# Narrow attention pieces that share PSUM bank pairs in a two-layer attention and expert kernel

## The chip, the cores and the metric

The kernel runs on one core of a Trainium2 chip. The metric is the device time of one execution in microseconds; the time before is the median of three runs. One further execution was taken with the hardware profiler, and all rows below come from it.

## The reference

The program computes two layers over 4 sequences of 1024 tokens of width 128. Each layer adds an attention and a mixture of 8 experts (two per token) to its input; both read the same normalised input. The change touches the attention of layer 1 alone. It has 16 heads of width 64 that share one latent:

```
latent = einsum('btc,rc->btr', hidden_states, basis_w)
lt = einsum('btr,hrs->bhts', latent, head_mats)
att = einsum('bhts,bus->bhtu', lt, latent) * (1.0 / sqrt(64))
att = where(causal, att, -inf)
att = softmax(att, axis=-1)
y = att @ v
```

## The kernel before

The attention of layer 1 works through 16 groups, q = 0 to 15: a group is one sequence and four heads, taken as two head pairs m = 0, 1. Two heads of 64 rows share the 128 rows of the matrix engine, so each score matmul comes as two halves, one per head, that write two neighbouring PSUM banks of 512 columns. The 1024 queries of a group are two halves c of 512. For each c the key tiles j of 128 are walked (those after the queries are skipped), so tiles on the diagonal leave narrower pieces: 512, 384, 256 and 128 queries. `SLOTS` lists these pieces: slots x = 0 to 3 are c = 0, with widths 512, 384, 256, 128; slots 4 to 7 are full pieces of c = 1, slots 8 to 11 its diagonal pieces, again 512 to 128 wide.

The softmax needs each query's maximum first. `BLOCKS` lists the pieces for that, of the same widths in the same slots, but for the next group: TensorE forms a rough product and VectorE reduces it (`tensor_reduce`, L1412). In `prepare_shift` VectorE makes the shift out of the maxima, `turn_shift` (L1195) turns it on TensorE, a DMA lays it out, and the score matmuls add it.

So in a slot TensorE does, in this order: scores of head pair 0 (`scores`, L1213, on the diagonal a mask, L1219), a maxima piece of the next group (`block`, L1179, mask L1185), the values of the slot before (`values`, L1235, four heads side by side, added up in banks 6 and 7), scores of head pair 1, and a second maxima piece. ScalarE takes the exp of each score piece out of PSUM (`exps`, L1339). `small_uses` puts the rarer work between slots: `latent_heads` (L1163, L1164), whose result ScalarE copies (L1327) and GpSimd splits, the turned shift, and the transposes of a finished group's output (`turn_out`, L1246).

Every one of these pieces, apart from the values, is a "use" of a ring of three pairs of banks: `banks_of` gives pair `PLACE[use] % 3`. `wait_for_banks` makes a use wait until the use three before it has been read: by the exp if it was a score piece (semaphore `exp1_done`), by VectorE's reduce if it was a maxima piece (`aux_free`). The order of uses is the order of the program text; each engine works through its own in order.

Group 0 has a prologue (its maxima) that runs, like group 0 itself, while GpSimd scatters the tokens of layer 1 to their experts by indirect DMAs (L343). Then all engines do the experts of layer 1 (L495 is the first step on each tile of expert rows), and then groups 1 to 15 follow. The last group has no maxima pieces. `COMBINES` spreads the gathering of the expert rows over the groups on VectorE (L1455, L1460).

Of the kernel before, what the change touches and what calls it, by code (L numbers as in the profile page):

```python
# [25 lines left out]
ALU = mybir.AluOpType  # L26
# [3 lines left out]
P = 128  # L30
# [52 lines left out]
def two_layers(nc, a, out):  # L83
    with ExitStack() as ctx:
# [912 lines left out]
        def combine(dve, l, m, k, tiles):  # L997
# [9 lines left out]
            for t in range(tiles):  # L1007
# [15 lines left out]
        SLOTS = [(0, j, P * j, 512 - P * j) for j in range(4)] + [(1, j, max(512, P * j), min(512, SEQ - P * j)) for j in range(TB)]  # L1023
        NS = len(SLOTS)
        BLOCKS = [(3, 0), (2, 0), (1, 0), (0, 0), (4, 0), (5, 0), (6, 0), (7, 0), (7, 1), (6, 1), (5, 1), (4, 1)]
        PROLOGUE = ([("latent", 0, 0)] + [("block", 0, x, m) for x in range(4) for m in range(2)]
                    + [("shift", 0, 0), ("latent", 0, 1)] + [("block", 0, x, m) for x in range(4, NS) for m in range(2)]
                    + [("shift", 0, 1), ("latent", 1, 0)])

        def small_uses(q, x):  # L1030

            return ([("latent", q + 1, 1)] if x == 0 and q + 1 < NG else []) + \
                   ([("shift", q, 1)] if x == 0 and q > 0 else []) + \
                   ([("output", q - 1)] if x == 3 and q > 0 else []) + \
                   ([("shift", q + 1, 0)] if x == 4 and q + 1 < NG else []) + \
                   ([("latent", q + 2, 0)] if x == 7 and q + 2 < NG else [])

        def all_uses():
            yield from PROLOGUE
            for q in range(NG):  # L1040
                for x in range(NS):
                    for m in range(2):
                        yield "score", q, x, m
                        if q + 1 < NG:
                            yield "block", q + 1, x, m
                    yield from small_uses(q, x)
            yield "output", NG - 1
# [87 lines left out]
        def attention1_pe(pe):  # L1135
# [31 lines left out]
            def block(q, x, m):  # L1167
                use = ("block", q, x, m)
                wait_for_banks(use)
                i, c = BLOCKS[x]  # L1170
                if x in (0, 4) and m == 0:
                    wait_for_latent(q, i // 4, False)
                b, _ = group_of(q)
                first, _ = banks_of(use)
                width = min(512, (i + 1) * P - 512 * c)
                own = (i + 1) * P - 512 * c <= 512
                halves = [slice(64 * half, 64 * half + 64) for half in range(2)]
                for half, rows in enumerate(halves):
                    mm = pe.matmul(PS[:, first + half, 0:width], lt_hi[rows, q % 2, i // 4, m, (i % 4) * P:(i % 4 + 1) * P],  # L1179
                                   lat_hi[rows, b * SEQ + c * 512:b * SEQ + c * 512 + width], start=True, stop=not own)  # L1180
                if own:
                    for x2 in range(2):
                        for half, rows in enumerate(halves):
                            skip = 64 if half != x2 else 0
                            mm = pe.matmul(PS[:, first + half, width - P + skip:width], ident16[x2][rows, :],  # L1185
                                           query_mask[x2][rows, skip:], start=False, stop=(x2 == 1))
# [12 lines left out]
            def scores(q, x, m):  # L1199
                use = ("score", q, x, m)  # L1200
                wait_for_banks(use)
                c, j, lo, width = SLOTS[x]
                if x in (0, 4) and m == 0:
# [4 lines left out]
                keys, queries = slice(b * SEQ + j * P, b * SEQ + (j + 1) * P), slice(lo - 512 * c, lo - 512 * c + width)  # L1208
                own = lo == j * P
                halves = [slice(64 * half, 64 * half + 64) for half in range(2)]  # L1210
                for n, (left, right) in enumerate(((lat_hi, lt_hi), (lat_hi, lt_lo), (lat_lo, lt_hi), (shift_unit, shift_rows))):
                    for half, rows in enumerate(halves):
                        mm = pe.matmul(PS[:, first + half, 0:width], left[rows, keys] if n < 3 else left[rows, :],  # L1213
                                       right[rows, q % 2, c, m, queries], start=(n == 0), stop=(n == 3 and not own))
                if own:
                    for x2 in range(2):
                        for half, rows in enumerate(halves):
                            cols = P if half != x2 else 64
                            mm = pe.matmul(PS[:, first + half, 0:cols], ident16[x2][rows, :], key_mask[x2][rows, 0:cols],  # L1219
                                           start=False, stop=(x2 == 1))  # L1220
                mm.then_inc(score_done, 1)

            def values(q, x):
                c, j, lo, width = SLOTS[x]
                pe.wait_ge(exp1_done, COUNT["score", q, x, 1])
                if j == 0:
                    if q == 0 and c == 0:
# [4 lines left out]
                for h in range(HG):  # L1232

                    v0 = ((b * TB + j) * HEADS + g * HG + h) * (HD + 1)
                    mm = pe.matmul(PS[32 * h:32 * h + 32, 6 + c, lo - 512 * c:lo - 512 * c + width],  # L1235
                                   v_flat[:, v0:v0 + 32], prob1[:, x % 2, h, 0:width],
                                   start=(j == 0), stop=(x in (3, NS - 1)), tile_position=(0, 32 * h))
# [24 lines left out]
            for q in range(NG):  # L1262
                if q == 1:
                    values(0, NS - 1)
                    pe.wait_ge(exp1_done, COUNT["score", 0, NS - 1, 1])
# [4 lines left out]
                for x in range(NS):  # L1270
# [7 lines left out]
                    scores(q, x, 1)  # L1278
# [36 lines left out]
        def attention1_act(act):  # L1315
# [16 lines left out]
            def exps(q, x, m):  # L1332
                use = ("score", q, x, m)
                width = SLOTS[x][3]
                act.wait_ge(score_done, COUNT[use])
                if m == 0 and q * NS + x >= 2:
                    act.wait_ge(pv1_done, q * NS + x - 1)
                _, banks = banks_of(use)
                act.activation(prob1[:, x % 2, 2 * m:2 * m + 2, 0:width], banks[:, :, 0:width],  # L1339
                               ACT.Exp, scale=RANK ** -0.5).then_inc(exp1_done, 1)  # L1340

            def copy_oT(q, c):
                act.wait_ge(pv1_done, q * NS + (4 if c == 0 else NS))
# [7 lines left out]
            for q in range(NG):  # L1351
# [3 lines left out]
                for x in range(NS):  # L1355
                    for m in range(2):
                        exps(q, x, m)
                    if x == 0 and q > 1:
                        copy_oT(q - 1, 1)
                    if x == 4:  # L1360
# [35 lines left out]
        def attention1_dve(dve):  # L1396
# [8 lines left out]
            def block(q, x, m):  # L1405
                use = ("block", q, x, m)
                i, c = BLOCKS[x]
                width = min(512, (i + 1) * P - 512 * c)
                column = i if (i + 1) * P - 512 * c <= 512 else TB - 4 + i
                dve.wait_ge(aux_full, COUNT[use])  # L1410
                _, banks = banks_of(use)
                dve.tensor_reduce(maxima1[:, q % 2, :, m, column], banks[:, :, 0:width], AX.X, ALU.max).then_inc(aux_free, 1)  # L1412

            def prepare_shift(q, half):
                k, done = q % 2, 5 * q + (0 if half == 0 else 2)
                m = maxima1[:, k, :, :, :].rearrange("p h m i -> p (h m) i")
                dve.wait_ge(aux_free, COUNT["block", q, 3 if half == 0 else NS - 1, 1])
# [10 lines left out]
            def prepare_shift_at(q, x):  # L1428
                if x in (3, NS - 1):
                    prepare_shift(q, 0 if x == 3 else 1)  # L1430
# [295 lines left out]
```

## Time and profile before

| | |
|---|---|
| median of 3 runs | 1369.3 us (1368.02 to 1370.43) |
| the profiled execution | 1371.56 us, of which the span of instructions is 1369.8 us |
| TensorE busy | 1179.5 us (86%) |
| VectorE busy | 875.0 us (64%) |
| ScalarE busy | 709.2 us (52%) |
| GpSimd busy | 428.8 us (31%) |
| mean granted TensorE clock | 0.946 of full speed |

Busy shares are means over stages that differ; the rows of the section below look into single stages. PE is TensorE, PEld its weight loads, DVE is VectorE, ACT is ScalarE, POOL is GpSimd. Ends of matmuls are modelled, so times on TensorE are best read from one start to the next.

### The profile page before, as it was taken

Reading aid. Unit: us, or ns where it says so; the run is one execution under the profiler, and the core shown is the slowest. Engines: PE = TensorE matmul, PEld = TensorE weight load, DVE = VectorE, ACT = ScalarE, POOL = GpSimd, SP = SyncE. Lnnn points to the kernel's source line nnn. Section 1 sums busy time; section 2 is a strip of 40 time slices with the busy share of each in tenths; the row PEclk is TensorE's granted clock in tenths of the full one; section 3 lists DMA queues with packets and bytes.
Section 4 is the critical chain, followed back from the end, with each engine's and each line's share of the span. In section 5 each row is a group of like instructions: output and inputs, shape, how many; then the busy total and the mean of one; then the engine's idle time right before and its main releaser. Section 6 shows DMA issues by size and latency. Waiting matters only on the chain.

```text
span 1369.8 us, 33524 instructions
## 1 busy us (share of the span) xinstructions
PE 1179.5 (86%) x11723; PEld 694.2 (51%) x11724; DVE 875.0 (64%) x1745; ACT 709.2 (52%) x1343; POOL 428.8 (31%) x397
## 2 busy tenths in 40 slices
PE   4768699999894836769999999999999999999997
PEld 4546567777563512246776444444444444444445
DVE  6745467787475887736666566666666666666633
ACT  4445366666442612535555555555555555555554
POOL 1067634444476027720000122222211222222220
PEclk9889899999997956989999999999999999999998
DMA  9522112111112001412221000000000000000002
GB/s 293 228 88 88 46 53 57 56 56 46 35 52 78 8 14 49 134 51 61 61 61 53 6 10 10 10 10 9 10 2 10 10 9 11 9 10 2 18 17 62
DMA packets 66260, 64.80 MB, mean 47 GB/s; under 512 B 11984, under 2 KB 57624, under 8 KB 66032
## 3 DMA queue, kind: packets, MB, share of 16 engines
q1 hardware_dynamic: 55632, 37.16, 9.2%
q0 software_dynamic: 10528, 26.23, 5.9%
q8 instruction: 73, 1.20, 0.4%
q14 instruction: 27, 0.22, 0.1%
HBM read 33.86 MB, written 29.23 MB: 46 GB/s over the span
## 4 chain that ended last, share of the span: by engine, by line
PE 60%; POOL 11%; issue 9%; DVE 8%; ACT 7%; DMA 2%; DVEq 1%; SPq 0%; ACTq 0%; POOLq 0%
PE PS L1213 17%; PE PS L1235 10%; POOL slots_in L343 10%; PE PS L507 10%; ACT arena L1339 6%; PE PS L1179 4%; PE PS L530 4%; PE PS L518 3%; PE PS L532 2%; PE PS L495 1%; DVE maxima L1412 1%; PE PS L1246 1%; PE PS L1219 1%; POOL arena L361 1%; DMA arena<-slots_out,slot 1%
## 5 line engine op out<-in xcount | busy, mean ns | idle before, releaser
L1412 DVE TENSOR_REDUCE maxima<-PS 128x2 f32<-128x1024 f32 (+3 forms) x384 | 366.0, 958 | 205.0 <-PE PS L1185 140.8
L1339 ACT ACTIVATE arena<-PS 128x1024 f32<-128x1024 f32 (+3 forms) x384 | 306.3, 811 | 271.4 <-PE PS L1219 164.1
L1213 PE MATMUL PS<-arena 64*128 64x512 f16 (+3 forms) x2304 | 254.6, 327 | 17.7 <-ACT arena L1339 11.1
L1504 POOL CAST arena<-arena 128x1024 f16<-128x1024 f32 x27 | 28.0, 1038 | 536.7 <-ACT arena L1327 536.7
L343 POOL DMA_INDIRECT slots_in<-XN,slot x128 | 136.8, 1069 | 148.4 <-DVE slot L867 100.3
L1213 PEld LDWEIGHTS PS<-arena 64*128 64x128 f16 x2304 | 85.0, 94 | 188.0 <-issue 96.4
L507 PE MATMUL PS<-weights,xeT 128*128 x852 | 164.9, 331 | 4.1 <-ACT xeT L655 0.6
L1235 PE MATMUL PS<-arena 128*32 128x512 f32 (+3 forms) x1536 | 163.9, 499 | 3.8 <-ACT arena L1339 3.7
L1179 PE MATMUL PS<-arena 64*128 64x512 f16 (+3 forms) x768 | 130.7, 338 | 39.1 <-DVE arena L1403 15.6
L1213 PE MATMUL PS<-arena,shift_unit 64*128 64x512 f16 (+3 forms) x768 | 125.9, 325 | 0.0
L530 PE MATMUL PS<-weights,arena 103*128 (+1 forms) x497 | 98.5, 274 | 8.2 <-DVE ye L961 7.1
L329 POOL TENSOR_TENSOR arena<-arena 128x408 f32<-128x408 f32 x71 | 74.6, 1051 | 96.5 <-DVE arena L933 96.5
L507 PEld LDWEIGHTS PS<-weights,xeT 128*128 128x128 f16 x852 | 81.5, 98 | 44.9 <-issue 12.8
L933 DVE TENSOR_TENSOR arena<-PS,arena 128x816 f32<-128x816 f32 x71 | 71.5, 1008 | 45.2 <-PE PS L507 38.1
L953 DVE TENSOR_TENSOR arena<-PS,arena 102x512 f16<-102x512 f32 (+1 forms) x142 | 88.2, 621 | 4.6 <-ACT arena L676 3.1
L532 PE MATMUL PS<-weights,arena 102*128 (+1 forms) x497 | 90.2, 220 | 0.0
L1179 PEld LDWEIGHTS PS<-arena 64*128 64x128 f16 x768 | 41.7, 95 | 86.3 <-ACT arena L1339 42.7
L620 ACT ACTIVATE arena<-PS,nmax 128x1024 f32<-128x1024 f32 x32 | 35.6, 1114 | 90.0 <-DVE rden L882 68.6
L518 PE MATMUL PS<-ident,arena 128*102 128x128 f32 (+1 forms) x497 | 78.3, 274 | 0.4 <-ACT arena L667 0.2
L676 ACT ACTIVATE arena<-PS 102x512 f16<-102x512 f32 (+1 forms) x142 | 76.0, 535 | 2.7 <-PE PS L518 2.6
L361 POOL DMA_INDIRECT gat<-slots_out,slot x64 | 61.1, 955 | 49.6 <-DVE X L1460 33.3
L361 POOL DMA_INDIRECT arena<-slots_out,slot x64 | 61.0, 953 | 37.4 <-issue 17.1
(178 smaller groups left out, 1904.0 us busy)
## 6 DMA issues: line engine op xcount, KB each, us to landing
slots_in<-gat POOLq DMA_DIRECT2D x2, 4608.0 KB, 21.0
xe<-slots_in SPq DMA_DIRECT2D x142, 64.0 KB, 1.8
slots_out<-ye SPq DMA_DIRECT2D x142, 64.0 KB, 1.5
arena<-in_w_in SPq DMA_DIRECT2D x4, 816.0 KB
arena<-in_b_in SPq DMA_DIRECT2D x1, 3264.0 KB, 18.0
arena<-in_w SPq DMA_DIRECT2D x4, 704.0 KB
X<-in_x SPq DMA_DIRECT2D x4, 512.0 KB, 6.3
slots_in<-XN,slot POOLq DMA_INDIRECT x128
```

What stands on the lines that cost most here:

```text
L343: pool.indirect_dma_start(out=slots_in[l], out_offset=bass.IndirectOffsetOnAxis(ap=slot[l][c][:, n:n + 1], axis=0), in_=XH[:, n, :], in_of ...
L361: pool.indirect_dma_start(out=gathered_rows[l][:, 2 * (n % buffers) + c, :], out_offset=None, in_=slots_out[l], in_offset=bass.IndirectOff ...
L507: mm = pe.matmul(PS[:, 2 * k + c, 0:FW], xeT_parts[:, k, x, :], w_in_parts[l][w][:, bass.ds(e, 1), c * FW:(c + 1) * FW], start=((x, w) == ...
L518: mm = pe.transpose(PS[0:m, 5 + 2 * k, c * P:(c + 1) * P], hid[:, k, f:f + m], ident[:])
L530: pe.matmul(bank, hidT[0:with_bias, k, 0, c, :], w_dn_parts[l][0:with_bias, bass.ds(e, 1), c, :], start=(c == 0), stop=False)
L532: mm = pe.matmul(bank[:, D:2 * D], hidT[0:m, k, 1, c, :], w_dn_parts[l][0:m, bass.ds(e, 1), c, 0:D], start=False, stop=(c == len(chunks) - 1))
L953: dve.tensor_tensor(hidT[0:rows, k, 1, :, :].rearrange("p a b -> p (a b)"), PS[0:rows, 5 + 2 * k, 0:cols], hidT[0:rows, k, 0, :, :].rearra ...
L1179: mm = pe.matmul(PS[:, first + half, 0:width], lt_hi[rows, q % 2, i // 4, m, (i % 4) * P:(i % 4 + 1) * P], lat_hi[rows, b * SEQ + c * 512: ...
L1213: mm = pe.matmul(PS[:, first + half, 0:width], left[rows, keys] if n < 3 else left[rows, :], right[rows, q % 2, c, m, queries], start=(n = ...
L1235: mm = pe.matmul(PS[32 * h:32 * h + 32, 6 + c, lo - 512 * c:lo - 512 * c + width], v_flat[:, v0:v0 + 32], prob1[:, x % 2, h, 0:width], sta ...
L1339: act.activation(prob1[:, x % 2, 2 * m:2 * m + 2, 0:width], banks[:, :, 0:width], ACT.Exp, scale=RANK ** -0.5).then_inc(exp1_done, 1)
L1412: dve.tensor_reduce(maxima1[:, q % 2, :, m, column], banks[:, :, 0:width], AX.X, ALU.max).then_inc(aux_free, 1)
```

## The change

The score pieces of one c are laid into uses anew: the piece of 384 and the one of 128 of the same head pair share a pair of banks (columns 0 to 384 and 384 to 512), and the two pieces of 256, of both head pairs, share one. A group has 18 score uses instead of 24, each 512 columns wide, and 10 slots instead of 12 (c = 0 in slots 0 to 2, c = 1 in slots 3 to 9). The slot with the two pieces of 256 (slots 2 and 9) has one score use. Maxima pieces of 256 of both head pairs share one use and one reduce, and so do those of 128; a group has 20 of them instead of 24. The small uses move to other slot numbers.

```diff
-        SLOTS = [(0, j, P * j, 512 - P * j) for j in range(4)] + [(1, j, max(512, P * j), min(512, SEQ - P * j)) for j in range(TB)]
+        def full(m, t):
+            return m, t, 0, 512
+
+        def score_slots(c):
+            own = 4 * c
+            return [(c, [[full(0, j)], [full(1, j)]]) for j in range(own + 1)] + \
+                   [(c, [[(m, own + 1, 0, 384), (m, own + 3, 384, 128)] for m in range(2)]),
+                    (c, [[(0, own + 2, 0, 256), (1, own + 2, 256, 256)]])]
+
+        def block_slots(c):
+            full_tiles = [3] if c == 0 else [7]
+            own = 4 * c
+            return [(c, [[full(0, i)], [full(1, i)]]) for i in full_tiles] + \
+                   [(c, [[(m, own + 2, 0, 384)] for m in range(2)]),
+                    (c, [[(m, own + 1 - n, 256 * m, 256 - 128 * n) for m in range(2)] for n in range(2)])]
+        SLOTS = score_slots(0) + score_slots(1)
+        BLOCKS = block_slots(0) + [(0, [[full(0, i)], [full(1, i)]]) for i in range(4, TB)] + block_slots(1)
...
-                   ([("output", q - 1)] if x == 3 and q > 0 else []) + \
-                   ([("shift", q + 1, 0)] if x == 4 and q + 1 < NG else []) + \
-                   ([("latent", q + 2, 0)] if x == 7 and q + 2 < NG else [])
+                   ([("output", q - 1)] if x == 2 and q > 0 else []) + \
+                   ([("shift", q + 1, 0)] if x == 3 and q + 1 < NG else []) + \
+                   ([("latent", q + 2, 0)] if x == 6 and q + 2 < NG else [])
...
-                for step, x in enumerate(((1, 2, 3, 5), (8, 9, 10, 11))[i]):
+                for step, x in enumerate(((1, 2, 4, 5), (6, 7, 8, 9))[i]):
...
+                tiles = [(j, at_col, width) for m, j, at_col, width in uses[0] if m == 0]
+                for j, at_col, width in tiles:
+                    for h in range(HG):
+
+                        v0 = ((b * TB + j) * HEADS + g * HG + h) * (HD + 1)
+                        mm = pe.matmul(PS[32 * h:32 * h + 32, 6 + c, 512 - width:512],
+                                       v_flat[:, v0:v0 + 32], prob1[:, x % 2, h, at_col:at_col + width],
+                                       start=(j == 0), stop=(x in (2, NS - 1)), tile_position=(0, 32 * h))
...
-                act.activation(prob1[:, x % 2, 2 * m:2 * m + 2, 0:width], banks[:, :, 0:width],
-                               ACT.Exp, scale=RANK ** -0.5).then_inc(exp1_done, 1)
+                if len(SLOTS[x][1]) == 2:
+                    act.activation(prob1[:, x % 2, 2 * n:2 * n + 2, :], banks, ACT.Exp, scale=RANK ** -0.5).then_inc(exp1_done, 1)
+                else:
+                    act.activation(prob1[:, x % 2, :, 0:256].rearrange("p (m a) t -> p m a t", m=2),
+                                   banks.rearrange("p a (m t) -> p m a t", m=2),
+                                   ACT.Exp, scale=RANK ** -0.5).then_inc(exp1_done, 1)
...
+                if len(pieces[n]) == 1:
+                    dve.tensor_reduce(maxima1[:, q % 2, :, m, column], banks[:, :, 0:width], AX.X, ALU.max).then_inc(aux_free, 1)
+                else:
+                    dve.tensor_reduce(maxima1[:, q % 2, :, :, column], banks.rearrange("p a (m t) -> p a m t", m=2)[:, :, :, 0:width],
+                                      AX.X, ALU.max).then_inc(aux_free, 1)
```

On TensorE, in slot 2 of a group, before: the first score piece of 256 with its mask, the first maxima piece of 256 (`query_mask` is its mask) and the values of slot 1. A bracket names the semaphores that the matmul waits for.

```order
L1213 MATMUL PS<-arena 128x256 [waits aux_free]
L1213 MATMUL PS<-arena 128x256 x5
L1213 MATMUL PS<-arena,shift_unit 128x256 x2
L1219 MATMUL PS<-key_mask,ident 128x64
L1219 MATMUL PS<-key_mask,ident 128x128 x2
L1219 MATMUL PS<-key_mask,ident 128x64
L1179 MATMUL PS<-arena 128x256 [waits exp1_done]
L1179 MATMUL PS<-arena 128x256
L1185 MATMUL PS<-query_mask,ident 128x128
L1185 MATMUL PS<-query_mask,ident 128x64 x2
L1185 MATMUL PS<-query_mask,ident 128x128
L1235 MATMUL PS<-arena 32x384 [waits exp1_done]
```

The same place after the change (line numbers are those of the changed file: L1232 and L1238 for the scores and their mask, L1196 for the maxima piece):

```order
L1232 MATMUL PS<-arena 128x256 [waits aux_free]
L1232 MATMUL PS<-arena 128x256 x5
L1232 MATMUL PS<-arena,shift_unit 128x256 x2
L1238 MATMUL PS<-key_mask,ident 128x64
L1238 MATMUL PS<-key_mask,ident 128x128 x2
L1238 MATMUL PS<-key_mask,ident 128x64
L1232 MATMUL PS<-arena 128x256 x6
L1232 MATMUL PS<-arena,shift_unit 128x256 x2
L1238 MATMUL PS<-key_mask,ident 128x64
L1238 MATMUL PS<-key_mask,ident 128x128 x2
L1238 MATMUL PS<-key_mask,ident 128x64
L1196 MATMUL PS<-arena 128x256 [waits exp1_done]
```

The score piece of the second head pair, which had a use of its own behind the values, now stands ahead of the maxima piece that waits for the exp.

On ScalarE, the exps of the last slots of a group and of slot 0 of the next, before (L1346 copies the finished output of a group):

```order
L1339 ACTIVATE arena<-PS 128x2x384 [waits pv1_done,score_done]
L1339 ACTIVATE arena<-PS 128x2x384 [waits score_done]
L1339 ACTIVATE arena<-PS 128x2x256 [waits pv1_done,score_done]
L1339 ACTIVATE arena<-PS 128x2x256 [waits score_done]
L1339 ACTIVATE arena<-PS 128x2x128 [waits pv1_done,score_done]
L1339 ACTIVATE arena<-PS 128x2x128 [waits score_done]
L1339 ACTIVATE arena<-PS 128x1024 [waits pv1_done,score_done]
L1339 ACTIVATE arena<-PS 128x1024 [waits score_done]
L1346 ACTIVATE arena<-PS 128x512 [waits aux_full,pv1_done]
```

And after, where L1361 is the exp of a use for one head pair, L1363 that for both, and L1371 the copy:

```order
L1361 ACTIVATE arena<-PS 128x1024 [waits pv1_done,score_done]
L1361 ACTIVATE arena<-PS 128x1024 [waits score_done]
L1363 ACTIVATE arena<-PS 128x4x256 [waits pv1_done,score_done]
L1361 ACTIVATE arena<-PS 128x1024 [waits pv1_done,score_done]
L1361 ACTIVATE arena<-PS 128x1024 [waits score_done]
L1371 ACTIVATE arena<-PS 128x512 [waits aux_full,pv1_done]
```

Six narrow exps have become three of 1024 elements, the last of them in four parts of 256; the last score use of a group now stands two uses of maxima ahead of the first scores of the next group.

## Rows read from the trace of the kernel before

**Rows 1.** Chain of waits, whole span: start us, us, what.
```profile
592.99 2.25 DMA slots_in<-XN,slot
...
771.88 1.04 PE PS L1213 x8
...
1290.40 1.04 PE PS L1213 x8
```
**Rows 2.** TensorE in order of time around 590 us: start, us, instruction, idle before.
```profile
587.01 0.43 PE L1235 MATMUL PS<-arena 128*32 128x128 f32 x8 [0.34 <-ACT arena L1339]
597.02 0.39 PE L495 MATMUL PS<-identh,xe 128*128 128x128 f16 x2 [9.57 <-DMA xe<-slots_in]
```
**Rows 3.** Busy time in one stretch: PE, PEld, DVE, ACT, POOL, clock, DMA.
```profile
900.00:1000.00 100.00, 95.84 (x1233) 43.36 (x1229) 63.38 (x91) 56.07 (x72) 27.83 (x23) 1.00 0.04 10
```
**Rows 4.** ScalarE's exps by shape, 800 to 1300 us: busy us, mean ns.
```profile
L1339 ACT ACTIVATE arena<-PS 128x1024 f32<-128x1024 f32 x151 | 154.7, 1024 | 121.7 <-PE PS L1213 87.2 <-PE PS L1219 32.6
L1339 ACT ACTIVATE arena<-PS 128x768 f32<-128x768 f32 x50 | 40.6, 811 | 38.6 <-PE PS L1219 37.1
L1339 ACT ACTIVATE arena<-PS 128x512 f32<-128x512 f32 x50 | 29.9, 597 | 33.0 <-PE PS L1219 33.0
```
**Rows 5.** VectorE's reduces by shape, 800 to 1300 us.
```profile
L1412 DVE TENSOR_REDUCE maxima<-PS 128x2 f32<-128x1024 f32 x151 | 185.1, 1226 | 87.0 <-PE PS L1179 49.7 <-PE PS L1185 34.9
...
L1412 DVE TENSOR_REDUCE maxima<-PS 128x2 f32<-128x512 f32 x50 | 34.6, 691 | 22.4 <-PE PS L1185 21.5
```
**Rows 6.** TensorE in order of time, slots 5 and 6.
```profile
1011.20 0.82 PE L1213 MATMUL PS<-arena 64*128 64x512 f16 x6 [0.74 <-ACT arena L1339]
...
1013.38 0.82 PE L1213 MATMUL PS<-arena 64*128 64x512 f16 x6
...
1014.25 0.38 PE L1179 MATMUL PS<-arena 64*128 64x512 f16 x2
1014.47 0.81 PE L1213 MATMUL PS<-arena 64*128 64x512 f16 x6
...
1015.53 0.39 PE L1179 MATMUL PS<-arena 64*128 64x512 f16 x2
1015.86 1.07 PE L1235 MATMUL PS<-arena 128*32 128x512 f32 x8
```
**Rows 7.** TensorE in order of time, slots 9 to 11, then slot 1.
```profile
1029.18 0.33 PE L1179 MATMUL PS<-arena 64*128 64x384 f16 x2
...
1029.43 0.49 PE L1213 MATMUL PS<-arena 64*128 64x256 f16 x6
...
1029.86 0.25 PE L1219 MATMUL PS<-key_mask,ident 64*128 64x64 bf16 x4
1030.25 0.28 PE L1179 MATMUL PS<-arena 64*128 64x256 f16 x2
...
1030.55 0.85 PE L1235 MATMUL PS<-arena 128*32 128x384 f32 x8
1031.33 0.50 PE L1213 MATMUL PS<-arena 64*128 64x256 f16 x6
...
1031.87 0.27 PE L1179 MATMUL PS<-arena 64*128 64x256 f16 x2
...
1032.06 0.33 PE L1213 MATMUL PS<-arena 64*128 64x128 f16 x6
...
1032.28 0.25 PE L1219 MATMUL PS<-key_mask,ident 64*128 64x64 bf16 x4
1032.72 0.23 PE L1179 MATMUL PS<-arena 64*128 64x128 f16 x2 [0.19 <-ACT arena L1339]
...
1039.11 0.25 PE L1219 MATMUL PS<-key_mask,ident 64*128 64x64 bf16 x4
...
1039.35 0.34 PE L1179 MATMUL PS<-arena 64*128 64x384 f16 x2
```
**Rows 8.** TensorE in order of time, values of slot 10 in the last group.
```profile
1344.06 0.64 PE L1235 MATMUL PS<-arena 128*32 128x256 f32 x8 [0.38 <-ACT arena L1339]
```

More of the change, by code:

```diff
@@ L1181, in block @@
[L1181 to L1186, printed above, removed]
+                for m, i, at_col, width in pieces[n]:
+                    own = i // 4 == c
+                    for half, rows in enumerate(halves):
+                        mm = pe.matmul(PS[:, first + half, at_col:at_col + width],
+                                       lt_hi[rows, q % 2, i // 4, m, (i % 4) * P:(i % 4 + 1) * P],
+                                       lat_hi[rows, b * SEQ + c * 512:b * SEQ + c * 512 + width], start=True, stop=not own)
+                    if own:
+                        for x2 in range(2):
+                            for half, rows in enumerate(halves):
+                                skip = 64 if half != x2 else 0
+                                mm = pe.matmul(PS[:, first + half, at_col + width - P + skip:at_col + width],
+                                               ident16[x2][rows, :], query_mask[x2][rows, skip:], start=False, stop=(x2 == 1))
@@ L1197, in turn_shift, with scores @@
                              identh[:]).then_inc(aux_full, 1)
-            def scores(q, x, m):
-                use = ("score", q, x, m)
+            def scores(q, x, n):
+                use = ("score", q, x, n)
                 wait_for_banks(use)
-                c, j, lo, width = SLOTS[x]
-                if x in (0, 4) and m == 0:
+                c, pieces = SLOTS[x]
+                if x in (0, 3) and n == 0:
                     wait_for_latent(q, c, True)
@@ L1207, in scores @@
                 first, _ = banks_of(use)
-                keys, queries = slice(b * SEQ + j * P, b * SEQ + (j + 1) * P), slice(lo - 512 * c, lo - 512 * c + width)
-                own = lo == j * P
                 halves = [slice(64 * half, 64 * half + 64) for half in range(2)]
[L1211 to L1214, printed above, removed]
@@ L1221, in scores @@
                 mm.then_inc(score_done, 1)
             def values(q, x):
[L1224 to L1227, printed above, removed]
+                c, uses = SLOTS[x]
+                pe.wait_ge(exp1_done, COUNT["score", q, x, len(uses) - 1])
+                if x in (0, 3):
+                    if q == 0 and x == 0:
                         pe.wait_ge(L[1]["routed"], 1)
@@ L1355, in attention1_act @@
                 for x in range(NS):
-                    for m in range(2):
-                        exps(q, x, m)
+                    for n in range(len(SLOTS[x][1])):
+                        exps(q, x, n)
                     if x == 0 and q > 1:
                         copy_oT(q - 1, 1)
-                    if x == 4:
+                    if x == 3:
                         copy_oT(q, 0)
```

81 lines of the change are left out of this document (39 added, 42 removed).

## Prediction

> **What bounds the kernel now.** I read the chain of waits first, then the stretches, then the order of work on TensorE around the narrow pieces. The chain shows two regimes. Up to 597 us the attention of group 0 is not on it: the chain runs through the indirect DMAs of GpSimd, whose last one lands at 592.99 + 2.25 us [rows 1], while TensorE ends group 0 at 587.01 + 0.43 us and then stands idle 9.57 us until the first expert rows arrive at 597.02 [rows 2]. Whatever the change saves in the prologue and in group 0 ends in that idle time. From the end of layer 1's experts on, the chain is TensorE with exps between: the same place of the loop comes at 771.88 and, 13 groups later, at 1290.40 [rows 1], so a group takes 518.52 / 13 = 39.89 us. In such a stretch TensorE is busy 95.84 of 100 us at a granted clock of 1.00, VectorE 63.38, ScalarE 56.07 [rows 3]. So TensorE is the bound, and a group can get shorter by no more than the time in which TensorE waits or is refilled.
>
> Where it waits is read from the starts. In a full slot the second score piece starts at 1013.38, its maxima piece at 1014.25 (0.87 us for the scores), the next slot's scores at 1014.47 (0.22 for the maxima); the next maxima piece should then start at 1014.47 + 0.87 = 1015.34 and starts at 1015.53 [rows 6]. It waits 0.19 us for banks that the exp of three uses earlier still reads. An exp over 1024 elements takes 1.024 us [rows 4]; the cover that TensorE has meanwhile is 0.22 + 0.87 = 1.09, so handing over (scores to exp, exp to TensorE) costs 1.09 + 0.19 - 1.024 = 0.26 us. The wait is thus: exp + 0.26 - cover. Narrow pieces shrink the cover faster than the exp, since an exp has a fixed part: 1024, 768 and 512 elements take 1.024, 0.811, 0.597 [rows 4], which is 0.17 + 0.83 per 1000.
>
> The rows bear that out. A score piece of 256 takes 1031.87 - 1031.33 = 0.54, of which the mask is 0.54 - (1029.86 - 1029.43) = 0.11. In slot 10 the first maxima piece should start at 1029.43 + 0.54 = 1029.97 and starts at 1030.25: 0.28 lost; the formula gives 0.811 + 0.26 - (0.25 + 0.54) = 0.28. In slot 11 it is 1032.28 + 0.11 = 1032.39 against 1032.72: 0.33 lost; formula 0.597 + 0.26 - (0.19 + 0.33) = 0.34 [rows 4, 7]. In slot 9 the formula gives 1.284 - (0.31 + 0.75) = 0.22, with 0.31 and 0.75 interpolated from the pieces above (estimate). The first half of the queries repeats it: slot 2 as slot 10, slot 3 as slot 11; slot 1 waits instead for ScalarE's copy of the latents, 1039.11 + 0.11 = 1039.22 against 1039.35, 0.13 [rows 7]. Narrow slots together lose 0.22 + 0.28 + 0.33 + 0.13 + 0.28 + 0.33 = 1.57 us a group. Besides these there are two waits of 0.19 in full slots and one of 0.74 behind the turned maxima [rows 6].
>
> **The change, part by part.** TensorE's matmuls stay the same in number, width and operands; no DMA is added or taken away. What changes is which of them share a use of the ring of three bank pairs.
>
> *Scores, 24 uses to 18.* The piece of 384 takes the piece of 128 along, the two pieces of 256 share one use. By the order, the first maxima piece behind a narrow score piece still waits for the exp three uses earlier, at both places shown. Now the covers. Slot 2 and slot 9 (new numbers): the exp before them is 1.024 + 0.26 = 1.284 long in all, the cover is a maxima piece of 384, 0.25, and two score pieces of 256, 1.08: 1.33, so nothing is lost. Slot 8: cover 0.31 + 0.75 + 0.33 = 1.39, nothing lost. Slot 1: the copy of the latents ends where it did, and TensorE arrives 0.33 later than the 0.13 it lost, so nothing. The 1.57 us of the narrow slots go. Three uses after the single score use now stand the next slot's first scores, and in slot 2 the transposes of the outputs; their cover is the maxima uses (0.40 + 0.28 estimated), 0.11 for entering the values and at least the values of 384, 1031.33 - 1030.55 = 0.78 [rows 7]: 1.57 against 1.284, covered.
>
> *The merged exp of four parts of 256.* Such a pattern does not stand in the trace. Below, it costs what two parts of 512 cost, 1.024; above, two exps of 512 elements, 2 x 0.597 = 1.19 [rows 4]. I take 1.03, nearest to the row with as many elements. With 1.19 it would need 1.45 of cover and has 1.57, so both ends cost nothing on TensorE.
>
> *Maxima, 24 uses to 20.* The pieces of 256 of both head pairs become one reduce over 1024 elements, those of 128 one over 512. Bounds: 1.226 and 0.691 below; above, two reduces of half the size, 2 x 0.691 = 1.38 and, with 0.16 fixed and 1.05 per 1000 elements, 2 x 0.43 = 0.86 [rows 5]. VectorE has some 14 us to spare in a group [rows 3], and what waits for these two is more than one score piece away: I take no cost. As a saving it is no term either, as TensorE's waits for maxima do not lie at these places.
>
> *Values, 12 visits to 10.* A maxima piece of a full slot takes 0.22 when scores follow, and 1015.86 - 1015.53 = 0.33 when values follow [rows 6]: entering costs 0.11, twice less a group, 0.22. The four extra matmuls of the 128 piece come right behind those of 384. Their weights could load under the others, which would save up to 0.15 (estimate) in each of two slots: 0 to 0.3 a group; I take 0.
>
> *Moved small uses.* Outputs at slot 2, the first shift at 3, latents at 0 and 6: in the order each has the same neighbours as before. The 0.74 behind the shift stays (a maxima piece of 0.22 and the shift cover an exp of 1.284), as do the two of 0.19. The combines of gathered rows move from slots 3 and 8 to 11 to slots 4 and 6 to 9; only group 14 has two sets that follow closely, with still two slots, near 7 us, for two DMAs.
>
> *The last group* has no maxima to cover the exps. There values wait for the exp, 0.38 as in [rows 8], at five narrow places and about as long at the end; at two merged places about 0.1 stays. With the two entries saved that is 6 x 0.38 - 0.2 + 0.22 = 2.3 us.
>
> *Sum.* 1.57 + 0.22 = 1.79 a group, 38.10 in place of 39.89; 14 groups 25.1; with the last 27.4; group 0 and prologue 0. The profiled execution took 1371.6 us for a span of 1369.8; its span becomes 1342.4. The median of the runs is 1369.3, 2.3 below the profiled execution; the same saving gives 1341.9 us.
>
> **The rivals.**
> *Later release.* A merged exp frees its banks 1.28 us after its scores, a narrow one freed them after 0.86 to 1.07. If the second piece in a use gives less cover than its matmuls (say half), slots 2 and 9 lose 1.284 - (0.25 + 0.54) = 0.49 each, slot 8 0.2: 1.2 of the 1.57 come back, and the time is 1369.3 - 14 x 0.6 - 2 = 1359. For it: a wait's length is what the exp takes, and only it. Against: the matmuls of one use have no wait between them. The Trainium skill, Trace Analysis, Optimizing Scalar/DVE Operations, speaks for this rival: where ScalarE and VectorE are not saturated and yet hold others up, breaking instructions up, not grouping, may finish work sooner. By that rule, 24 short exps should beat 18 long ones; the rows at slots 10 and 11 show the short ones losing more than the full ones.
>
> *VectorE decides (slower).* If the reduces over four parts ran at twice the row's price, 2.45 and 1.38, all maxima behind them come 1.9 late. From slot 9 to the latents of the next slot 0 VectorE has about 0.85 to spare, from slot 2 to slot 3's second scores about 0.7 (estimates from the rows of 6 and 7): 1.05 + 1.2 come on TensorE, 2.25 against 1.79 saved, 14 x 0.46 - 2 = 4 us slower: 1374. It turns the sign at about 1.9 times the price. Against: the reduces grow evenly with the elements, 0.691 to 1.226 [rows 5].
>
> *No change.* If something outside these waits set the group's length (gathers, the halves of latents on GpSimd), the waits would only move: 1369. Against: GpSimd is busy 27.83 of 100 us there [rows 3].
>
> *More.* Values loading weights under each other, 0.3 x 14: 1337.
>
> **How the numbers follow.** The likeliest case, 0.75, has its own range of 1338 to 1348: three covers are within 0.05 to 0.1 of what they must hide, and 0.15 at each would be 6 us. More gain 0.10 (1332 to 1338), later release 0.08 (1348 to 1362), no change 0.04, slower 0.03. Within 0.2% of 1369.3, 2.7 us, is about what a measurement of this kernel can't tell from no change. Range for 8 in 10 and a little over: 1333 to 1352. Faster 0.93, same 0.04, slower 0.03.
>
> **What would show it.** In the changed trace: the same place of the loop every 38.1 us; 18 exps a group, all of about 1.02; the maxima piece behind the scores of slots 2, 8 and 9 starting as soon as the scores end; 0.19 and 0.74 unchanged; the wait for the first expert rows longer than 9.57 with the rows still at about 597. The prediction is wrong if the group keeps a wait of some tenths at slots 2 and 9, if the reduces of four parts of 256 take over 1.6 us, or if the indirect DMAs end elsewhere than 595.

## The result and the profile after

The changed kernel takes 1330.3 us, the median of four runs (1329.0 to 1337.9), against 1368.9 for the kernel before run beside it: a ratio of 0.973 with a 95% interval of 0.969 to 0.977. The forecast was 1341.9 in a range of 1333 to 1352: the sign is right, the gain is 38.5 us where 27.4 were forecast. The profiled execution took 1329.8, its span 1328.0, 41.8 below that of before.

The chain of waits has the landmarks of [rows 1]: the last indirect DMA of layer 1's scatter, one place of the loop, and the same place 13 groups later.

```profile
585.71 2.23 DMA slots_in<-XN,slot
...
764.32 1.04 PE PS L1232 x8
...
1253.55 1.04 PE PS L1232 x8
```

The 41.8 us divide by them. To the first landmark of the loop 771.88 - 764.32 = 7.56 us were gained, where nothing of group 0 and the prologue was to count; in the 13 groups 518.52 - 489.23 = 29.29, that is 2.253 a group (period 37.63 for 39.89) for 1.79 forecast; behind them 4.95: 1.40 in the rest of group 14, 3.01 in the last group, 0.54 behind it.

The first landmark lies in the middle of group 1. Its first scores, before and then after, start 8.15 us apart:

```profile
755.24 0.82 PE L1213 MATMUL PS<-arena 64*128 64x512 f16 x6 [0.70 <-DVE ye L961]
```

```profile
747.09 1.36 PE L1232 MATMUL PS<-arena 64*128 64x512 f16 x6 [0.70 <-DVE ye L961]
```

So the first half of group 1 lost 0.59 of them again. From 747 to 751 us the granted clock was 0.57: TensorE ran most of it at 1.2 in place of 2.4 GHz. The first 4 us of the group had 1.00 before. In both, TensorE had just waited 0.35, 0.90 and 0.70 us for VectorE.

TensorE around 590 us answers to [rows 2]: its wait for the first expert rows grew from 9.57 to 14.51 us, as a hidden gain would have it, but the rows also came 7.1 us sooner.

```profile
574.72 0.64 PE L1256 MATMUL PS<-arena 128*32 128x256 f32 x8
589.88 0.39 PE L495 MATMUL PS<-identh,xe 128*128 128x128 f16 x2 [14.51 <-DMA xe<-slots_in]
```

The busy time in the stretch of [rows 3] (PE, PEld, DVE, ACT, POOL, clock): TensorE is fuller still.

```profile
900.00:1000.00 100.00, 96.92 (x1249) 44.58 (x1248) 67.04 (x90) 56.64 (x59) 23.44 (x18) 1.00 0.03 8
```

The exps of [rows 4] and the reduces of [rows 5], 800 to 1300 us: four parts of 256 cost what two of 512 do, on both engines.

```profile
L1361 ACT ACTIVATE arena<-PS 128x1024 f32<-128x1024 f32 x219 | 223.9, 1023 | 209.1 <-PE PS L1232 110.2 <-PE PS L1238 96.8
L1363 ACT ACTIVATE arena<-PS 128x1024 f32<-128x1024 f32 x26 | 26.6, 1024 | 6.7 <-PE PS L1238 6.6
```

```profile
L1440 DVE TENSOR_REDUCE maxima<-PS 128x4 f32<-128x1024 f32 x25 | 30.7, 1226 | 8.6 <-PE PS L1203 8.6
L1440 DVE TENSOR_REDUCE maxima<-PS 128x4 f32<-128x512 f32 x25 | 17.3, 693 | 4.1 <-PE PS L1203 4.1
```

TensorE in slots 8 and 9, and the place behind the shift, answer to [rows 6, 7]. The maxima pieces start 0.08 and 0.09 us after the last mask (1005.98 to 1006.06, 1009.66 to 1009.75): no wait is left there. One visit takes the values of 384 and 128 columns. The 0.75 behind the shift stands as it did.

```profile
990.12 0.82 PE L1232 MATMUL PS<-arena 64*128 64x512 f16 x6 [0.75 <-ACT arena L1361]
...
1005.98 0.25 PE L1238 MATMUL PS<-key_mask,ident 64*128 64x64 bf16 x4
1006.06 0.33 PE L1196 MATMUL PS<-arena 64*128 64x384 f16 x2
...
1009.66 0.25 PE L1238 MATMUL PS<-key_mask,ident 64*128 64x64 bf16 x4
1009.75 0.28 PE L1196 MATMUL PS<-arena 64*128 64x256 f16 x2
...
1010.23 1.07 PE L1256 MATMUL PS<-arena 128*32 128x384 f32 x16
1011.24 0.23 PE L1196 MATMUL PS<-arena 64*128 64x128 f16 x2
```

The first 6 us are won in a place that the change does not touch. These are the first expert steps of layer 0, before and after:

```profile
172.26 0.37 PE L495 MATMUL PS<-identh,xe 128*128 128x128 f16 x2 [12.36 <-DMA xe<-slots_in]
```

```profile
166.04 0.37 PE L495 MATMUL PS<-identh,xe 128*128 128x128 f16 x2 [4.61 <-DMA xe<-slots_in]
```

They wait for layer 0's scatter, 64 indirect DMAs issued by GpSimd from 73.8 us on (L343). Meanwhile VectorE rounds the expert weights (L316, a subtraction with both inputs in SBUF). Before, VectorE and GpSimd around the second rounding:

```profile
96.36 1.86 DVE L316 TENSOR_TENSOR weights<-arena,weights 128x1632 f16<-128x1632 f32 x1 [3.33 <-ACT weights L311]
```

```profile
96.42 2.65 POOL L343 DMA_INDIRECT slots_in<-XN,slot  x1 [0.30 <-issue]
99.37 0.97 POOL L343 DMA_INDIRECT slots_in<-XN,slot  x1 [0.30 <-issue]
```

And after:

```profile
97.77 1.93 DVE L316 TENSOR_TENSOR weights<-arena,weights 128x1632 f16<-128x1632 f32 x1 [3.33 <-ACT weights L311]
```

```profile
97.80 0.97 POOL L343 DMA_INDIRECT slots_in<-XN,slot  x1 [0.30 <-issue]
99.08 1.46 POOL L343 DMA_INDIRECT slots_in<-XN,slot  x1 [0.30 <-issue]
```

An issue takes 0.97 us. Begun 0.06 us behind the subtraction it took 2.65, until 0.85 after the subtraction's end; begun 0.03 behind, it went through, and only the next was held, to 1.46. Before, this held issue came back at 103.20 and 109.98, so GpSimd issued four DMAs in each 6.78 us; after, five in 6.85.

The holds are not all of it. What the 64 issues take above 0.97 us each comes to 7.81 us before and 3.82 after: 4.0 of the 6.2. The rest lies in two pauses that GpSimd makes behind the 28th and the 56th of the 64 DMAs, before and after:

```profile
118.33 0.97 POOL L343 DMA_INDIRECT slots_in<-XN,slot  x1 [3.14 <-issue]
159.18 0.97 POOL L343 DMA_INDIRECT slots_in<-XN,slot  x1 [3.54 <-issue]
```

```profile
113.62 0.96 POOL L343 DMA_INDIRECT slots_in<-XN,slot  x1 [2.42 <-issue]
152.85 0.97 POOL L343 DMA_INDIRECT slots_in<-XN,slot  x1 [2.10 <-issue]
```

### The profile page after: what moved, and what is told of

It is laid out like the page before. It is cut to its first block, busy times and chain, and to the rows that moved or that the text cites. A ratio compares the mean times of both kernels' runs of the same rounds, so it can differ in the third digit from the quotient of the medians.

```text
span 1328.0 us, 33332 instructions
## 1 busy us (share of the span) xinstructions
PE 1150.4 (87%) x11723; PEld 688.9 (52%) x11724; DVE 863.1 (65%) x1681; ACT 697.7 (53%) x1247; POOL 424.5 (32%) x397
## 4 chain that ended last, share of the span: by engine, by line
PE 66%; POOL 11%; issue 9%; DVE 8%; ACT 3%; DMA 2%; DVEq 1%; SPq 0%; ACTq 0%; POOLq 0%
PE PS L1232 19%; PE PS L1256 10%; PE PS L507 10%; POOL slots_in L343 10%; PE PS L1196 5%; PE PS L530 4%; PE PS L518 4%; PE PS L532 2%; ACT arena L1361 2%; PE PS L1238 1%; PE PS L1203 1%; PE PS L495 1%; DVE maxima L1438 1%; PE PS L1267 1%; POOL arena L361 1%
## 5 line engine op out<-in xcount | busy, mean ns | idle before, releaser
L1438 DVE TENSOR_REDUCE maxima<-PS 128x2 f32<-128x1024 f32 (+1 forms) x256 | 295.2, 1158 | 171.2 <-PE PS L1203 105.9
L1361 ACT ACTIVATE arena<-PS 128x1024 f32<-128x1024 f32 x256 | 261.4, 1023 | 239.1 <-PE PS L1232 120.9
L1232 PE MATMUL PS<-arena 64*128 64x512 f16 (+3 forms) x2304 | 254.5, 327 | 16.3 <-ACT arena L1361 10.8
L343 POOL DMA_INDIRECT slots_in<-XN,slot x128 | 132.8, 1038 | 146.2 <-DVE slot L867 100.3
L1232 PEld LDWEIGHTS PS<-arena 64*128 64x128 f16 x2304 | 87.8, 95 | 160.4 <-issue 89.0
L1256 PE MATMUL PS<-arena 128*32 128x512 f32 (+3 forms) x1536 | 157.5, 497 | 1.2 <-ACT arena L1361 0.9
L1196 PE MATMUL PS<-arena 64*128 64x512 f16 (+3 forms) x768 | 125.8, 338 | 26.6 <-DVE arena L1428 15.6
L1232 PE MATMUL PS<-arena,shift_unit 64*128 64x512 f16 (+3 forms) x768 | 126.0, 325 | 0.0
L1196 PEld LDWEIGHTS PS<-arena 64*128 64x128 f16 x768 | 42.6, 95 | 65.8 <-ACT arena L1361 20.8
L662 ACT ACTIVATE arena<-PS 128x352 f32<-128x352 f32 x71 | 32.9, 463 | 80.2 <-PE PS L507 80.2
```

Of the source, the lines that this page charges most:

```text
L343: pool.indirect_dma_start(out=slots_in[l], out_offset=bass.IndirectOffsetOnAxis(ap=slot[l][c][:, n:n + 1], axis=0), in_=XH[:, n, :], in_of ...
L1196: mm = pe.matmul(PS[:, first + half, at_col:at_col + width], lt_hi[rows, q % 2, i // 4, m, (i % 4) * P:(i % 4 + 1) * P], lat_hi[rows, b * ...
L1232: mm = pe.matmul(PS[:, first + half, at_col:at_col + width], left[rows, keys] if t < 3 else left[rows, :], right[rows, q % 2, c, m, querie ...
L1256: mm = pe.matmul(PS[32 * h:32 * h + 32, 6 + c, 512 - width:512], v_flat[:, v0:v0 + 32], prob1[:, x % 2, h, at_col:at_col + width], start=( ...
L1361: act.activation(prob1[:, x % 2, 2 * n:2 * n + 2, :], banks, ACT.Exp, scale=RANK ** -0.5).then_inc(exp1_done, 1)
```

## The experiments

The periods below are taken from ScalarE's copies of the first half of an output, 11 groups apart (before: 851.49 to 1290.24). "First step" is the first expert step of layer 0; period, first step and span are those of the profiled execution. Each ratio is to the kernel before as run beside that kernel (medians 1368.9 to 1369.6). All times are us.

| kernel | first step | period | span | median | ratio to before, 95% |
|---|---|---|---|---|---|
| before | 172.26 | 39.89 | 1369.8 | 1368.9 | |
| changed | 166.04 | 37.63 | 1328.0 | 1330.3 | 0.973 (0.969, 0.977) |
| before_rounds_late | 167.20 | 39.89 | 1363.9 | 1365.3 | 0.997 (0.995, 0.999) |
| after_first_round_late | 172.76 | 37.63 | 1338.0 | 1336.5 | 0.977 (0.973, 0.980) |
| before_halves | 164.59 | 39.88 | 1361.0 | 1361.4 | 0.994 (0.992, 0.996) |
| after_halves | 164.14 | 37.63 | 1323.0 | 1324.8 | 0.969 (0.965, 0.972) |
| scores_alone | 165.89 | 38.89 | 1342.9 | 1348.2 | 0.987 (0.983, 0.990) |
| maxima_alone | 171.25 | 39.50 | 1361.7 | 1363.4 | 0.997 (0.995, 0.999) |
| scores_alone_spread | 173.33 | 40.56 | 1371.5 | 1375.4 | 1.005 (1.003, 1.006) |
| values_apart | 171.51 | 38.01 | 1341.3 | 1342.4 | 0.980 (0.978, 0.981) |
| shift_later | 165.09 | 37.19 | 1321.4 | 1325.8 | 0.969 (0.967, 0.971) |
| shift_later_halves | 164.79 | 37.18 | 1318.5 | 1320.4 | 0.964 (0.962, 0.966) |

**Layer 0: whose are the 6 us?** Two kernels shift the subtraction against the issues.

before_rounds_late (`spare` is a tile of its own):

```diff
+            if l == 0 and r > 0:
+                dve.memset(spare[:], 0.0)
             dve.tensor_tensor(lo, whole, hi, ALU.subtract).then_inc(weights_split[l], 1)
```

> The kernel before, with a memset of 128 columns on VectorE in front of the rounding subtractions of layer 0 (L316) 1 to 7, not of 0, which puts each of them some 0.1 to 0.2 us later. Theory (scatter phase): in the kernel before an indirect DMA of layer 0's scatter that is issued 0.06 us behind the start of a subtraction is held until 0.85 us after its end (2.65 us for 0.97), three times over, and in the changed kernel one that was issued 0.03 us behind it was not held. With the subtractions moved so, the next issue comes ahead of them, the scatter ends at about 163 in place of 169, the first expert step of layer 0 starts near 166 in place of 172.3, and the time falls by 5 to 7 us, to about 1362 to 1364. Rival (the 6 us belong to the changed attention code): 172 and 1368 to 1370, as before.

after_first_round_late has the same with `r == 0`.

> The changed kernel, with the same memset in front of subtraction 0 alone, which makes the end of its hold, and so every issue up to subtraction 1, some 0.1 to 0.2 us later against that. Theory (scatter phase): the issue that slipped in 0.03 us behind subtraction 1 now starts 0.1 us or more behind it and is held; the first expert step of layer 0 starts near 172 in place of 166 and the time rises by 5 to 7 us, to 1335 to 1338. Rival (the 6 us belong to the changed attention code): 166 and 1329 to 1331.

Both went over to the other kernel's pattern, the second in two of its three roundings (the third began 0.04 us ahead of an issue, which passed). before_rounds_late, second rounding: the issue at 97.22 is ahead of the subtraction and passes, the next is held for half a microsecond.

```profile
97.31 1.80 DVE L320 TENSOR_TENSOR weights<-arena,weights 128x1632 f16<-128x1632 f32 x1
```

```profile
97.22 0.97 POOL L347 DMA_INDIRECT slots_in<-XN,slot  x1 [0.30 <-issue]
98.49 1.46 POOL L347 DMA_INDIRECT slots_in<-XN,slot  x1 [0.30 <-issue]
```

after_first_round_late: the issue is 0.05 behind it and held to 2.65.

```profile
95.59 1.86 DVE L320 TENSOR_TENSOR weights<-arena,weights 128x1632 f16<-128x1632 f32 x1 [3.33 <-ACT weights L313]
```

```profile
95.64 2.65 POOL L347 DMA_INDIRECT slots_in<-XN,slot  x1 [0.30 <-issue]
```

The first step came 5.1 us sooner in the one and 6.7 later in the other, which decides against the rival; and values_apart, below, whose code ahead of group 1 differs from the changed kernel's only in how group 0 visits its values, has it at 171.51. But the holds are only part of both: they changed by 2.8 and 2.9 us, the two pauses by 2.5 and 4.5 (to 4.18 and 9.00 in all), and the second scatter began 0.9 sooner. In the five executions with holds of 2.65 the two pauses come to 5.5 to 9.0 us, in the other seven to 4.2 to 5.4; no run shows whether the holds make them longer. The totals followed by 3.6 us (1.4 to 3.4 fewer than expected) and, against the changed kernel's 1330.3, by 6.1. Run again, the kernel before itself lay between 1362.2 and 1372.7 in 19 executions, four of them under 1365; this fits a kernel that falls into either pattern by chance, but only one of its executions has a trace.

Then the hold was made short in both kernels, and the change measured between them.

```diff
-            dve.tensor_tensor(lo, whole, hi, ALU.subtract).then_inc(weights_split[l], 1)
+            half = whole.shape[1] // 2
+            dve.tensor_tensor(lo[:, 0:half, :], whole[:, 0:half, :], hi[:, 0:half, :], ALU.subtract)
+            dve.tensor_tensor(lo[:, half:, :], whole[:, half:, :], hi[:, half:, :], ALU.subtract).then_inc(weights_split[l], 1)
```

> The kernel before, with every rounding subtraction of both layers done as two of half the size, as in shift_later_halves: no long hold of an indirect DMA in layer 0. Theory (the change itself is worth 34 us, and 6 to 7 us of the 41.8 between the two profiled executions came from layer 0's scatter): the first expert step of layer 0 starts at 164 to 167, the time is 1358 to 1362. Rival (layer 0's stage belongs to the change): 172 and 1367 to 1370.

> The changed kernel with the same halves. Theory: the first expert step of layer 0 again at 164 to 167, the time 1324 to 1328, and so 33 to 36 us below before_halves. Rival: 1322 to 1328 and 40 to 42 us below it.

The first steps are now alike, 164.59 and 164.14, and before_halves takes 8.2 us less than before. An issue is held by the first half alone: here, in after_halves, it ends 0.85 us after that half (97.73 to 98.58), although the second runs from 97.65:

```profile
96.72 1.01 DVE L317 TENSOR_TENSOR weights<-arena,weights 128x816 f16<-128x816 f32 x1 [3.33 <-ACT weights L311]
97.65 1.00 DVE L318 TENSOR_TENSOR weights<-arena,weights 128x816 f16<-128x816 f32 x1
```

```profile
97.13 1.45 POOL L345 DMA_INDIRECT slots_in<-XN,slot  x1 [0.30 <-issue]
```

The medians are 36.6 us apart, just over the 33 to 36 expected; the spans 38.0. Of these, 13 groups are 29.3 and the end 5.3; 3.3 still lie ahead of the first landmark. 1.05 of them are group 1's own first half, which ran at one clock in both. The others were there at its start (747.01 and 744.72), 2.2 already at the first expert rows of layer 1 (589.57 and 587.36), as that scatter took 87.4 us in the one and 85.9 in the other. That layer 1's part falls by chance too was not tried by itself. This leaves 35.7 of the 38.0 for the groups and what follows them.

**The group: scores or maxima?**

scores_alone splits the maxima uses again (and makes the loops run over four of them):

```diff
-                    (c, [[(m, own + 1 - n, 256 * m, 256 - 128 * n) for m in range(2)] for n in range(2)])]
+                    (c, [[(m, own + 1 - n, 0, 256 - 128 * n)] for n in range(2) for m in range(2)])]
```

> The score pieces share banks as in the change (18 exponentials a group); the maxima pieces stay narrow and apart, 24 a group, four of them in slots 2 and 9. Theory (the wait for narrow exponentials is what went): the period of a group falls from 39.89 to 37.6 to 38.0 us, nearly all of the 2.25 that the change brought. Rival (each use of the ring costs TensorE a fill and a drain, whoever owns it; four score uses and four maxima uses went): half of it, about 38.8.

maxima_alone goes back to the 12 score slots and merges only these:

```diff
-                    (c, [[(m, own + 1 - n, 256 * m, 256 - 128 * n) for m in range(2)] for n in range(2)])]
+                    (c, [[(m, own + 1, 256 * m, 256) for m in range(2)]]), (c, [[(m, own, 256 * m, 128) for m in range(2)]])]
...
```

(the score slots and the slot numbers go back as well)

> The score pieces as before (12 slots, 24 exponentials a group); the 256- and the 128-column maxima pieces of both head pairs in one piece each, 20 a group, placed behind the first score piece of their slot. Theory (waits for narrow exponentials): the period stays within 0.4 of 39.89, and may rise, as fewer pieces lie under those exponentials. Rival (each use costs a fill and a drain): about 38.8.

The scores alone gained 0.99 a group, missing what I expected, the maxima 0.39, together 1.38 of 2.25. The 0.39 too lie mostly in waits for exps. In slots 3 and 11 of maxima_alone the merged piece of 128 stands three uses behind a maxima piece, and starts 0.09 us after the mask, where 0.35 were lost; the values behind it start 0.17 late. That is 2 x (0.35 - 0.17) = 0.36.

```profile
988.47 0.25 PE L1237 MATMUL PS<-key_mask,ident 64*128 64x64 bf16 x4
988.56 0.22 PE L1195 MATMUL PS<-arena 64*128 64x128 f16 x2
...
989.10 0.64 PE L1255 MATMUL PS<-arena 128*32 128x256 f32 x8
```

In scores_alone all narrow waits for exps are gone, but two new ones have come, for VectorE:

```profile
1018.87 0.82 PE L1232 MATMUL PS<-arena 64*128 64x512 f16 x6 [0.51 <-DVE maxima L1439]
...
1030.74 1.09 PE L1267 MATMUL PS<-ident,arena 128*128 128x128 f32 x8 [0.51 <-DVE maxima L1439]
```

Behind the two pieces of 128 the next use of the ring finds the reduce of the second 256 piece still running; the two pieces cover only 0.28 us of it. I took this crowding for the cause and spread the pieces, three to a slot:

```diff
-            return [(c, [[full(0, i)], [full(1, i)]]) for i in full_tiles] + \
-                   [(c, [[(m, own + 2, 0, 384)] for m in range(2)]),
-                    (c, [[(m, own + 1 - n, 0, 256 - 128 * n)] for n in range(2) for m in range(2)])]
+            return [(c, [[full(0, i)], [full(1, i)], [(0, own + 1, 0, 256)]]) for i in full_tiles] + \
+                   [(c, [[(0, own + 2, 0, 384)], [(1, own + 2, 0, 384)], [(1, own + 1, 0, 256)]]),
+                    (c, [[(m, own, 0, 128)] for m in range(2)])]
```

> As scores_alone (18 exponentials, 24 narrow maxima pieces a group), but the maxima pieces stand at most three to a slot, in slots 0 to 2 and 7 to 9, in place of four in slots 2 and 9. Theory (the 0.51 us that TensorE waited there twice a group for VectorE's maxima is what kept scores_alone from the whole gain, and the merging of the maxima is worth what it spares of that): the waits of 0.51 go and the period is 37.8 to 38.1 us. Rival (a narrow maxima use costs TensorE itself, wherever it stands): it stays near 38.9.

The 0.51 are gone, and yet the period rose to 40.56: neither theory. Where a third maxima piece ends a slot, the next use stands three behind a score piece, and waits for its exp, four times a group for 0.62 to 0.68 us; two of them:

```profile
992.86 0.50 PE L1232 MATMUL PS<-arena 64*128 64x256 f16 x6 [0.68 <-ACT arena L1362]
...
999.46 0.39 PE L1180 MATMUL PS<-arena,heads_hl 128*128 128x512 f16 x1 [0.62 <-ACT arena L1362]
```

So with scores in 10 slots, 24 narrow maxima cost a wait in both of the places where I put them; the merged maxima keep the alternation of scores and maxima in the ring. That is worth 2.25 - 0.99 = 1.26 a group, though alone it is worth 0.39.

**The values.** values_apart visits the 128 columns separately, behind the second maxima piece:

```diff
-                    if x > 0:
+                    if x in (2, NS - 1):
+                        values(q, x - 1, 0)
+                    elif x > 0:
                         values(q, x - 1)
...
                         block(q + 1, x, 1)
+                    if x in (2, NS - 1):
+                        values(q, x - 1, 1)
```

> The changed kernel with the values of the 128-column tile of a shared slot as a visit of their own behind the slot's second maxima piece, in place of in one visit of 1.01 us behind the 384 columns. Theory (a visit of two tiles spares the entry of a visit, 0.11, and 0.13 more as its weights load under the matmuls before): the period rises by 0.4 to 0.5 us to 38.0 to 38.15, and the time by 6 to 7 us where layer 0 runs alike. Rival (only the entries count, as forecast): 37.75 to 37.9.

```profile
1020.94 0.85 PE L1256 MATMUL PS<-arena 128*32 128x384 f32 x8
1021.73 0.23 PE L1196 MATMUL PS<-arena 64*128 64x128 f16 x2
...
1022.11 0.43 PE L1256 MATMUL PS<-arena 128*32 128x128 f32 x8
1022.47 0.82 PE L1232 MATMUL PS<-arena 64*128 64x512 f16 x6
```

Apart they take 0.79 + 0.36 = 1.15, together 1.01 (1010.23 to 1011.24): 0.14 in each of two slots, above. The period rose by 0.38, against 0.4 to 0.5 expected; 0.38 is 0.28 and one entry of 0.10, which I read from the order: in slot 2 the outputs stand behind the visit and had paid the other entry already.

**The 0.75 behind the shift.** The rule of cover, tried on a wait that the change left alone:

```diff
                     scores(q, x, 0)
+                    if x == 4 and q + 1 < NG:
+                        turn_shift(q + 1, 0)
```

(with its copy on VectorE ahead of that slot's maxima, and taken out of slot 3)

> The changed kernel with the turn of the shifts of the first half (the lone narrow use at the end of slot 3, behind which the next score piece waits 0.75 us for an exponential) put behind the first score piece of slot 4, and its copy on VectorE ahead of the maxima of that slot. Theory (the rule of cover): that wait goes or falls to 0.2, the period falls from 37.63 to 36.9 to 37.1 us, the time by 8 to 10 us to about 1320. Rival (it turns up again at the next use of that pair, or behind the copy of the shifts): 37.5 to 37.8.

> As shift_later, with every rounding subtraction of both layers done as two of half the size. Theory (an indirect DMA is held to the end of the one subtraction that runs when it asks): no hold is longer than about 1.8 us, 0.9 less than the longest now, the first expert step of layer 0 starts at 165 to 167.5 whatever the phase, layer 1's scatter takes 1 to 2 us less, and the time is 0 to 4 us under that of shift_later. Rival (two subtractions in a row hold it as long as one): holds of up to 2.65 us as before, and the same time within 3 us either way.

The wait is gone, and the period fell to 37.19, 0.45 less where 0.5 to 0.7 were expected. The time fell by 4.5 us where 8 to 10 were expected; the profiled execution had layer 1's first expert rows 2.8 us later, at 592.70. The turn itself now waits, and by the same rule: it stands three uses behind a score piece whose exp ends at 987.31 + 1.02 = 988.33. It starts 1.16 us after the scores before it, which take 0.87: 0.29 late, the 0.19 of a full slot and an entry of 0.10 as before values. 0.75 - 0.29 = 0.46.

```profile
987.31 1.02 ACT L1364 ACTIVATE arena<-PS 128x1024 f32<-128x1024 f32 x1 [0.73 <-PE PS L1233]
```

```profile
987.32 0.81 PE L1233 MATMUL PS<-arena 64*128 64x512 f16 x6
987.97 0.38 PE L1233 MATMUL PS<-arena,shift_unit 64*128 64x512 f16 x2
988.48 0.22 PE L1214 MATMUL PS<-identh,shift 128*32 128x128 f16 x1
988.81 0.39 PE L1197 MATMUL PS<-arena 64*128 64x512 f16 x2
```

With the halves the time is 1320.4 us, below both kernels and 5.4 below shift_later (expected 0 to 4); layer 1's scatter took 86.0 us for 90.2.

## Why the prediction was wrong

**The step that failed first: "group 0 and prologue 0".** That their own gain is hidden held (the wait grew to 14.51). But it took everything ahead of group 1 as fixed, and wrote that the forecast is wrong if the indirect DMAs end elsewhere than 595; they ended at 587.9, and group 1 began 8.15 us sooner. The four kernels above show that 6.2 of these hang on where layer 0's roundings fall against the issues, and not on the new code: this part of the gain was luck. The holds are 4.0 of it, the pauses 2.2, and what sets the pauses stays open. 0.9 more were gained up to layer 1's first expert rows and 1.0 over its experts, where the granted clock from 590 to 700 us was 0.94 before and 0.97 after; no run assigns these two.

**The term that was mis-sized: values, "0 to 0.3 a group; I take 0".** Measured 0.28, and 0.38 with an entry.

**Narrow waits, 1.57.** The mechanism held; the size was 1.70. I had put a mask at 0.11, where the undisturbed rows above show 0.09: slot 10 then lost 1030.25 - 1029.86 - 0.09 = 0.30, slot 11 0.35, slot 1 0.15 [rows 7], slots 2 and 3 again 0.30 and 0.35, and slot 9, which I had interpolated, 987.20 - 986.87 - 0.08 = 0.25 by its own rows of before:

```profile
986.87 0.25 PE L1219 MATMUL PS<-key_mask,ident 64*128 64x64 bf16 x4
987.20 0.34 PE L1179 MATMUL PS<-arena 64*128 64x384 f16 x2
```

With two entries of 0.10 (forecast 0.22 for both) and 0.28 of values that is 2.18 of the 2.25; 0.07 stays unassigned. 2.25 - 1.79 = 0.46 a group is 6.4 us in 14 groups; the profiled execution shows 5.0, as the lower clock took some 1.6 from the first. The last group gave 3.0 for 2.3 (first score 1312.26 and 1274.01, the outputs behind it 1346.83 and 1305.57).

**What held.** The covers in slots 2, 8 and 9, the exps of 1.02 and reduces of 1.226 and 0.693, the waits of 0.20 and 0.75 left alone. "Maxima: no term" holds for VectorE's time, but not as a saving: merging alone gained 0.39, and the scores' gain needed it, as scores_alone shows. The rival of later release fell: longer exps brought no wait. The Trainium skill, Perfetto Trace Analysis, Optimizing Scalar/DVE Operations, spoke for breaking up where ScalarE is not saturated; here, with ScalarE busy 56.64 of 100 us, grouping took the waits away. "More" came true in the size of its term, 0.28 x 14 = 3.9 us; that the weight loads save it was not tested. The surplus of 41.8 - 27.4 = 14.4 us is 8.15 ahead of group 1, 5.0 in the 14 groups, 0.7 in the last group and 0.5 behind it.

## What to carry to other kernels

In a ring of buffers the wait is what the reader takes, plus the handover, less the work that stands between; so a narrow use is bad twice, for its own reader's fixed part and as cover for others, and the order of kinds in the ring matters as much as their number. A forecast from one profiled execution should look in the stages that the change doesn't touch for a place where two engines meet by hundredths of a microsecond, and widen the range by what the other pattern costs. Where such a place lies on the path, shortening the blocking instruction pays more than timing it.

## What the runs showed of the hardware

A VectorE subtraction with both inputs in SBUF holds GpSimd's issue of an indirect DMA. In the nine profiled executions with undivided subtractions in layer 0, 14 issues that began from 0.30 us ahead to 0.04 behind a subtraction's start were not held; all 63 held ones began 0.04 to 1.32 behind it and ended 0.83 to 0.86 us after the subtraction did, whatever its length (1.16 to 1.93 us). An issue that slipped in at 0.03 or 0.04 lengthened the subtraction from 1.86 to 1.92 or 1.93. The Trainium skill, SBUF — State Buffer, Who interferes with whom, says that a VectorE instruction with two SBUF inputs contends with a GpSimd instruction that reads SBUF; by the same page's Summary: rules for kernel authors, the second of them to issue is blocked until the first finishes. The trace agrees where the subtraction comes first, with 2.65 us for 0.97. Where the issue came first, by 0.14 to 0.30 us in four cases, the subtraction started 0.03 to 0.04 us behind ScalarE's half of the rounding, as elsewhere, and took 1.86 or 1.23 us, no longer than with no issue beside it; here the page and the trace differ, and the measurement decides.

Behind the 28th and the 56th of the 64 indirect DMAs of layer 0 GpSimd paused in all twelve profiled executions, for 2.1 to 4.7 us.

Two neighbouring value tiles in one run of matmuls take 0.14 us less than in two visits.
